# Row maxima handed over by half units, with the causal mask of the row scores moved from VectorE to TensorE

## The chip, the cores and the metric

The kernel runs on one core of a Trainium2 chip. Its time is the device time of one launch in microseconds (us). The engines are TensorE (PE in the trace; its weight loads are PEld), VectorE (DVE), ScalarE (ACT), GpSimd (POOL) and SyncE (SP), which issues nearly all DMAs. Each engine runs its own list of instructions in order, and semaphores tie the lists together. Products land in PSUM, eight banks of 512 columns.

## The reference

The input is `x`, 4 batches of 1024 tokens of 128 features. Two blocks follow each other, each with a residual:

```
x = x + ln(attention0(ln(x)))          # causal, 16 query heads of 8, 4 key heads, a LayerNorm and Wo inside
x = x + ln(ffn(ln(x)))
ffn(s):  y = ln1(s + attention1(s))    # 16 heads of 8, not causal
         z = sum over the top 2 of 8 experts of gate * (relu(y W1 + b1) W2 + b2)
         return ln2(y + z)
```

A softmax needs each row's maximum before its exponentials. The causal one covers keys up to the query's own place.

## The kernel before

**Units and steps.** An attention is cut into units of one batch and 4 heads: 16 causal units (`a = 0`) and 16 full ones (`a = 1`), in the order of `ORDER`. A unit has 12 steps (causal) or 16 (full), one for each pair of a chunk `c` of 512 queries and a tile `kt` of 128 keys that it needs; there are 448 steps in all. All engines walk over the same program steps `t` from `FIRST` to `END`.

**What happens in a step.** In step `t` TensorE makes the transposed scores of step `t + 1` (`scores`, line 509, keys on partitions; on the diagonal two products `lower` and `upper`, line 516, add the mask), then ScalarE exponentiates them (`exps`), and TensorE multiplies step `t - 1`'s exponentials with the values (`values`, line 533, eight instructions to a step). The maximum enters those scores as three further rows of the query operand, so it has to be known before. For that TensorE makes the scores a second time, `LEAD` = 22 steps earlier and with queries on partitions (`row_pair`, line 493), four rows of up to 512 keys to a step, and VectorE takes the maximum of each (`row_max`): a plain reduction (line 686) off the diagonal; on the diagonal an operation that adds the mask `causal` and reduces in one (line 683), with a read of its accumulator behind it.

**The handover of the maxima.** When a unit's last row is done (step `ROWS_END[u]`), VectorE merges the two halves (line 690). POOL splits the result into three bf16 parts (`split`, lines 964 to 967). Two steps later TensorE transposes them (`maxima`, line 478), the first thing it does in that step, waiting for the split; VectorE copies them out (line 673), SP stores them to DRAM and, a step later, loads them into the query operand.

**What lies beside.** The rest of the work is cut into pieces that `Schedule` places on steps: `prep` (LayerNorm, projections, splitting queries and keys in three bf16 parts with the piece "second"), `out` (the end of a causal attention, with LayerNorms `ln1` and `ln2`), `moe` (the same for the full one, with `ln4`, then gates and experts, `ln5`, `ln6`). A "heavy" piece, one with products on TensorE, is at most one to a step until step `LAST - LEAD`, two afterwards. Of a LayerNorm, VectorE takes the statistics (line 697) and POOL does the rest (`normalise`: lines 975 to 985, then lines 991 and 992 for gains or line 1024 for the residual). In its step POOL issues the pieces first and the split after them:

```
for piece in side(t):  ...            # normalise and the others
for u in range(len(ORDER)):
    if ROWS_END[u] == t:
        split(u)
```

In a step VectorE does two row maxima, then the pieces, then the other two row maxima (and the merge behind the last).

**Banks.** Seven PSUM banks are shared by all products; the class `Banks` fixes beforehand which product goes to which, and TensorE waits for the engine that read the last product there.

Of the kernel before, what the change touches and what calls it, by code (L numbers as in the profile page):

```python
# [5 lines left out]
BF16 = mybir.dt.bfloat16  # L6
# [27 lines left out]
LEAD = 22  # L34
# [5 lines left out]
         ((0, 0, range(4)), (0, 1, range(4)), (0, 2, range(3)), (1, 0, range(4)), (0, 2, range(3, 4)),  # L40
# [5 lines left out]

def steps_of(a):
    return [(c, kt) for c in range(NC) for kt in range(NT) if a == 1 or kt * P < (c + 1) * CH]


def rows_of(a):

    out = []
    for qt in range(NT):
# [7 lines left out]
STEPS = [steps_of(a) for a in range(2)]  # L62
ROWSOF = [rows_of(a) for a in range(2)]
BASE = []
AT = []
for u_, (a_, _, _) in enumerate(ORDER):
    BASE.append(len(AT))
    AT += [(u_, s_) for s_ in range(len(STEPS[a_]))]
LAST = len(AT)
ROWS_END = [BASE[u] + len(STEPS[ORDER[u][0]]) - 1 - LEAD for u in range(len(ORDER))]  # L70
# [3 lines left out]
def batch_end(a, b):  # L74
    u = UNIT_NO[(a, b, UPB - 1)]
    return BASE[u] + len(STEPS[a])


def batch_base(a, b):
    return BASE[UNIT_NO[(a, b, 0)]]  # L80


def parity(u):

    return sum(ORDER[v][0] == ORDER[u][0] for v in range(u)) % 2


class Schedule:
# [59 lines left out]
    def out(self, b, t):  # L148
        t = self.outputs("out", b, t)
        self.put(("out", b, "ln1"), t, False)  # L150
        t = self.put(("out", b, "yt"), t + 4)
        t = self.put(("out", b, "w", 0), t + 2)
        t = self.put(("out", b, "w", 1), t + 1)
        return self.put(("out", b, "ln2"), t, False)

    def front(self, b, t):
# [4 lines left out]
        self.put(("moe", b, "ln4"), t, False)  # L161
# [87 lines left out]

def width_of(t):  # L250

    u, s = AT[t]
    a = ORDER[u][0]
    c, kt = STEPS[a][s]
    return CH - (max(0, kt * P - c * CH) if a == 0 else 0)
# [3 lines left out]
for t_ in range(FIRST, END):  # L259
    for u_ in range(len(ORDER)):  # L260
        if ROWS_END[u_] + 2 == t_:
            banks.product(("max", u_), "vector", 1, MAKING["max"], READING["max"])
    if -LEAD <= t_ < LAST - LEAD:
        u_, s_ = AT[t_ + LEAD]
        for r_ in range(0, 2):
            width_ = ROWSOF[ORDER[u_][0]][4 * s_ + r_][2] / CH
            banks.product(("row", u_, 4 * s_ + r_), "vector", 1, 0.11 * width_, 0.1 + 0.53 * width_)
# [13 lines left out]
    if -LEAD <= t_ < LAST - LEAD:  # L281
        u_, s_ = AT[t_ + LEAD]
        for r_ in range(2, 4):
            width_ = ROWSOF[ORDER[u_][0]][4 * s_ + r_][2] / CH
            banks.product(("row", u_, 4 * s_ + r_), "vector", 1, 0.11 * width_, 0.1 + 0.53 * width_)
# [4 lines left out]
def sandwich(nc, x_d, wq1, bq1, wk1, bk1, wv1, bv1, lng1, lnb1, wo1, bo1,  # L290
# [13 lines left out]
    with ctx:  # L304
# [3 lines left out]
        m_st = dram("m_st", (len(ORDER), NT, 2, MROWS, 2, P), BF16)  # L308
# [22 lines left out]
        causal, masked = sb("causal", [P, CH]), [sb(f"masked{k}", [P, CH], BF16) for k in range(2)]  # L331
# [11 lines left out]
        mx = [[sb(f"mx{a}{k}", [P, NT, 4, 2]) for k in range(2)] for a in range(2)]  # L343
        nm, nm2 = [sb(f"nm{k}", [P, NT * 4]) for k in range(2)], sb("nm2", [P, NT * 4])
        mparts = [sb(f"mparts{k}", [P, NT, 2, MROWS, 2], BF16) for k in range(2)]
        mrow = sb("mrow", [NT * 4 * MROWS, P], BF16)
# [25 lines left out]
        max_loaded = [sem(f"max_loaded{k}") for k in range(QRING)]  # L372
# [72 lines left out]
        def off(a, c, kt):  # L445
            return max(0, kt * P - c * CH) if a == 0 else 0

        def chunk_end(u, s):
            steps = STEPS[ORDER[u][0]]
            return s == len(steps) - 1 or steps[s + 1][0] != steps[s][0]  # L450

        def chunks_ended(t):

            return sum(chunk_end(*AT[i]) for i in range(t + 1))

        ENDED = [chunks_ended(t) for t in range(LAST)]


        def pe_program(pe):
# [15 lines left out]
            def maxima(u):  # L475
                pe.wait_ge(max_split, u + 1)
                bank = new_narrow(("max", u)).bitcast(BF16)
                nc.tensor.transpose(bank[0:NT * 4 * MROWS, 0:P],
                                    mparts[u % 2][:, :, :, :, :].rearrange("p t r m g -> p (t r m g)"),
                                    identb[:, :]).then_inc(vector_ready, 1)  # L480

            def row_pair(t, first):
                u, s = AT[t + LEAD]
                a = ORDER[u][0]
                r = 4 * s + first
                qt, half, width, g, _ = ROWSOF[a][r]
                if r == 0:
                    pe.wait_ge(qk_loaded[u % QRING], 64 * (u // QRING + 1))
                q, k = QB[u % QRING], KB[u % QRING]
                for hp in range(2):  # L490
                    rows = slice(64 * hp, 64 * hp + ROWS)
                    bank = new_narrow(("row", u, r + hp))
                    nc.tensor.matmul(bank[:, 0:width], q[rows, g, qt * P:(qt + 1) * P],  # L493
                                     k[rows, g, half * CH:half * CH + width],
                                     start=True, stop=True).then_inc(vector_ready, 1)

            def scores(t, g):
                u, s = AT[t]
                a = ORDER[u][0]
                c, kt = STEPS[a][s]  # L500
                o = off(a, c, kt)
                if s == 0 and g == 0:
                    pe.wait_ge(max_loaded[u % QRING], 32 * (u // QRING + 1))
# [16 lines left out]
            def values(t):  # L520
                u, s = AT[t]
                a, b, gr = ORDER[u]
                j = PREPS.index((a, b))
                c, kt = STEPS[a][s]
                o = off(a, c, kt)
                if s == 0:
# [4 lines left out]
                for h in range(HG):  # L531
# [4 lines left out]
                                           start=kt == 0, stop=chunk_end(u, s), skip_group_check=True)  # L536
# [96 lines left out]
            for t in range(FIRST, END):  # L633
                for u in range(len(ORDER)):
                    if ROWS_END[u] + 2 == t:
                        maxima(u)
# [21 lines left out]
        def dve_program(dve):  # L658
# [11 lines left out]
            def maxima(u):  # L670
                wait(dve, max_stored, 16 * u)
                bank = ready(("max", u)).bitcast(BF16)
                V.tensor_copy(mrow[:, :], bank[0:NT * 4 * MROWS, 0:P]).then_inc(vector_taken, 1)

            def row_max(u, r):
                a = ORDER[u][0]
                qt, half, width, g, hp = ROWSOF[a][r]
                bank = ready(("row", u, r))
                top = mx[a][parity(u)][:, qt, 2 * hp + g, half:half + 1]
# [542 lines left out]
```

## Time and profile before

| | |
|---|---|
| median of 3 runs | 1577.48 us (1576.12 to 1582.91) |
| the profiled execution | 1580.87 us |
| its span, first to last instruction | 1578.6 us |
| mean granted TensorE clock in it | 0.937 |
| TensorE busy | 1393.6 us (88%) |
| VectorE busy | 1216.7 us (77%) |
| ScalarE busy | 1007.6 us (64%) |
| POOL busy | 374.5 us (24%) |

The clock is the share of full speed that TensorE was granted, whose two levels are 1.2 and 2.4 GHz. Times in the trace count from the first instruction. A busy share is an average over stretches with different limits, so the waits and single stretches say more than these shares.

### The profile page before, as it was taken

How to read it: one execution, taken by the hardware profiler on the slowest of the kernel's cores; microseconds unless marked ns; L12 is line 12 of the kernel's file. 1: busy time of each engine (PE TensorE's matmuls, PEld its weight loads, DVE VectorE, ACT ScalarE, POOL GpSimd, SP SyncE). 2: the span in 40 equal slices, each digit the busy share in tenths (PEclk: the TensorE clock that was granted, in tenths of full speed). 3: DMA queues.
4: the chain of work that ended last, by engine and by line, in shares of the span. 5: the costliest groups of instructions: out<-in, count | busy, mean ns of one | idle time of the engine just before them, and what ended most of it. 6: DMA issues, size and time to landing. Idle time of an engine off the chain costs nothing.

```text
span 1578.6 us, 28016 instructions
## 1 busy us (share of the span) xinstructions
PE 1393.6 (88%) x10140; PEld 523.9 (33%) x10140; DVE 1216.7 (77%) x2972; ACT 1007.6 (64%) x1444; POOL 374.5 (24%) x791
## 2 busy tenths in 40 slices
PE   2578988998999999989999979999999999999495
PEld 1123333333322222322333433433333332344363
DVE  2578888788899999877977858999899998722232
ACT  2127776765778887765787545677877776775131
POOL 5241004402410000321330420133321041021514
PEclk9569999998999999998999988999999998999598
DMA  3633222131131111130131211021201110000000
GB/s 92 166 102 111 44 47 46 40 95 42 26 105 26 26 27 42 32 99 18 23 101 31 48 24 26 7 47 24 92 18 32 38 26 11 6 3 18 15 1 14
DMA packets 61081, 70.68 MB, mean 45 GB/s; under 512 B 18768, under 2 KB 33040, under 8 KB 60944
## 3 DMA queue, kind: packets, MB, share of 16 engines
q1 hardware_dynamic: 60944, 68.90, 17.5%
q8 instruction: 81, 1.33, 0.4%
q14 instruction: 56, 0.46, 0.1%
HBM read 35.97 MB, written 32.77 MB: 44 GB/s over the span
## 4 chain that ended last, share of the span: by engine, by line
PE 64%; DVE 16%; POOL 7%; ACT 5%; issue 4%; DMA 2%; SPq 2%; POOLq 0%; ACTq 0%; DVEq 0%
PE PS L533 20%; PE PS L493 12%; DVE mx L686 10%; PE PS L509 9%; PE PS L618 8%; PE PS L629 8%; ACT PR L868 3%; PE PS L552 2%; DVE bnst L697 2%; PE PS L471 2%; DMA L<-o_st 1%; SPq L1123 1%; DVE masked L683 1%; POOL rstd L983 1%; PE PS L516 1%
## 5 line engine op out<-in xcount | busy, mean ns | idle before, releaser
L686 DVE TENSOR_REDUCE mx<-PS 128x1 f32<-128x512 f32 x1280 | 804.7, 682 | 85.1 <-PE PS L493 82.2
L868 ACT ACTIVATE PR<-PS 128x1024 f32<-128x1024 f32 (+3 forms) x645 | 589.4, 927 | 257.6 <-PE PS L509 158.4
L533 PE MATMUL PS<-PR,vsb 128*32 128x512 f32 (+3 forms) x3584 | 447.4, 572 | 0.0
L493 PE MATMUL PS<-K,Q 48*128 48x512 bf16 (+3 forms) x1792 | 405.1, 376 | 47.9 <-DMA K<-k_st 23.2
L509 PE MATMUL PS<-Q,K 51*128 51x512 bf16 (+3 forms) x1792 | 319.0, 367 | 39.4 <-ACT PR L868 13.9
L493 PEld LDWEIGHTS PS<-K,Q 48*128 48x128 bf16 x1792 | 118.3, 94 | 462.9 <-DVE mx L686 155.7
L683 DVE CUSTOM_DVE_ANT_0 masked<-PS,causal 128x384 bf16<-128x384 f32 (+3 forms) x512 | 224.9, 486 | 59.9 <-PE PS L493 58.2
L870 ACT ACTIVATE PR<-PS 128x512 f32<-128x512 f32 (+3 forms) x251 | 141.6, 564 | 89.2 <-PE PS L509 71.2
L964 POOL CAST mparts<-nm 128x32 bf16<-128x32 f32 x32 | 6.8, 211 | 653.9 <-DVE nm L690 653.8
L813 DVE SCALAR_TENSOR_TENSOR acc<-PS,wt,acc 128x128 f32<-128x128 f32 x256 | 77.8, 345 | 108.1 <-PE PS L629 104.4
L509 PEld LDWEIGHTS PS<-Q,K 51*128 51x128 bf16 x1792 | 89.9, 95 | 213.0 <-DVE mx L686 62.0
L618 PE MATMUL PS<-xTm,w 128*128 128x512 f32 x256 | 146.4, 657 | 3.1 <-DVE acc L813 2.9
L629 PE MATMUL PS<-w,hT 128*128 128x128 f32 x1024 | 146.3, 287 | 0.8 <-ACT hT L934 0.7
L629 PEld LDWEIGHTS PS<-w,hT 128*128 128x128 f32 x1024 | 129.3, 194 | 51.1 <-issue 29.0
L871 ACT ACTIVATE PR<-PS 128x512 f32<-128x512 f32 (+3 forms) x251 | 141.9, 565 | 0.0
L934 ACT ACTIVATE hT<-PS,b 128x512 f32<-128x512 f32 x128 | 88.0, 687 | 70.5 <-PE PS L618 69.7
L533 PEld LDWEIGHTS PS<-PR,vsb 128*32 128x32 f32 x3584 | 71.4, 109 | 116.3 <-issue 111.8
L975 POOL TENSOR_TENSOR nmean<-bnst 128x8 f32<-128x8 f32 (+1 forms) x36 | 7.4, 207 | 378.3 <-DVE bnst L697 378.3
L516 PE MATMUL PS<-lower 64*128 64x128 bf16 x512 | 57.5, 220 | 0.0
L887 ACT COPY xT<-PS 128x1024 f32<-128x1024 f32 x8 | 8.1, 1013 | 77.1 <-PE PS L471 77.1
L516 PE MATMUL PS<-upper 64*128 64x128 bf16 x512 | 56.7, 217 | 0.0
L618 PEld LDWEIGHTS PS<-xTm,w 128*128 128x128 f32 x256 | 40.4, 197 | 33.3 <-issue 13.6
(112 smaller groups left out, 949.6 us busy)
## 6 DMA issues: line engine op xcount, KB each, us to landing
q_st<-part SPq DMA_DIRECT2D x48, 256.0 KB, 3.4
k_st<-part SPq DMA_DIRECT2D x48, 256.0 KB, 4.0
Q<-q_st SPq DMA_DIRECT2D x64, 192.0 KB, 3.6
K<-k_st SPq DMA_DIRECT2D x64, 192.0 KB, 4.6
o_st<-OS SPq DMA_DIRECT2D x256, 18.0 KB
oT<-o_st SPq DMA_DIRECT2D x8, 512.0 KB, 4.6
X<-in_L_attn_x_dram SPq DMA_DIRECT2D x4, 512.0 KB, 5.2
out_dram<-acc SPq DMA_DIRECT2D x8, 256.0 KB, 2.3
```

Of the source, the lines that this page charges most:

```text
L493: nc.tensor.matmul(bank[:, 0:width], q[rows, g, qt * P:(qt + 1) * P], k[rows, g, half * CH:half * CH + width], start=True, stop=True).then ...
L509: ins = nc.tensor.matmul(PS[:, of[hp], o:CH], k[rows, g, kt * P:(kt + 1) * P], q[rows, g, c * CH + o:(c + 1) * CH], start=True, stop=not d ...
L516: ins = nc.tensor.matmul(PS[:, of[hp], o:o + P], part[rows, 0, :], part[rows, 1, :], start=False, stop=part is upper)
L533: ins = nc.tensor.matmul(PS[32 * h:32 * h + 32, AC, o:CH], vsb[j % VRING][:, kt, 9 * head:9 * head + 32], PR[t % PRING][:, h, o:CH], start ...
L618: nc.tensor.matmul(new_narrow(piece), w1_s[:, e, f * P:(f + 1) * P], xTm[b % 2][:, c * CH:(c + 1) * CH], start=True, stop=True).then_inc(s ...
L629: ins = nc.tensor.matmul(bank[:, t * D:(t + 1) * D], hT[m % 2][:, f, tt * P:(tt + 1) * P], w2_s[:, e, f, :], start=f == 0, stop=f == 1)
L683: V.tensor_tensor_reduce(masked[no % 2][:, 0:width], bank[:, 0:width], causal[:, CH - width:CH], -1.0, 3e38, ALU.add, ALU.min, top).then_i ...
L686: V.tensor_reduce(top, bank[:, 0:width], AX.X, ALU.max, negate=True).then_inc(vector_taken, 1)
L868: A.activation(to[:, 2 * g:2 * g + 2, o:CH], PS[:, lo:hi + 1, o:CH], ACT.Exp).then_inc(scalar_taken, 1)
L870: A.activation(to[:, 2 * g, o:CH], PS[:, lo, o:CH], ACT.Exp)
L871: A.activation(to[:, 2 * g + 1, o:CH], PS[:, hi, o:CH], ACT.Exp).then_inc(scalar_taken, 1)
L934: A.activation(hT[m % 2][:, f, :], ready(piece), ACT.Relu, bias=b1_s[:, m % E, f:f + 1]).then_inc(scalar_taken, 1)
```

## The change

1. **Half units.** The maxima are handed over for each chunk of 512 queries of a unit (a "part" `w` of `SUBS`), 64 times in place of 32. `ROWS_END` now has one entry for a part. Where a part has only one half of keys (the first chunk of a causal unit) the maxima go straight to `nm`, and no merge is needed.
2. **Lead.** `LEAD` is 14 in place of 22. The program begins 8 steps later (`FIRST` is -28 in place of -36) and ends at the same step (516).
3. **Mask.** Rows on the diagonal get two more products on TensorE, `lower` and `upper`, onto their last 128 columns; VectorE takes a plain maximum everywhere.
4. **LayerNorms.** `prep`, `out` and `front` place their LayerNorms by the new function `norm`, which moves one to a later step while a part's rows end one or two steps after it.
5. **Order of units.** The four full units of batch 0 start after the first unit of batch 2's causal attention, not after the third.
6. **Opening.** VectorE clears the K buffers after the first LayerNorm's statistics, not before; the key parts of batch 0 are stored from ScalarE's queue (`store_parts(act, j, 1)`).

The core of the diff:

```diff
-LEAD = 22
+LEAD = 14
+MX = NT // NC * 4 * MROWS
...
-         ((0, 0, range(4)), (0, 1, range(4)), (0, 2, range(3)), (1, 0, range(4)), (0, 2, range(3, 4)),
+         ((0, 0, range(4)), (0, 1, range(4)), (0, 2, range(1)), (1, 0, range(4)), (0, 2, range(1, 4)),
...
+SUBS = [(u, c) for u in range(len(ORDER)) for c in range(NC)]
...
-ROWS_END = [BASE[u] + len(STEPS[ORDER[u][0]]) - 1 - LEAD for u in range(len(ORDER))]
+ROWS_END = [BASE[w] + steps_in(w) - 1 - LEAD for w in range(len(SUBS))]
...
+    def norm(self, piece, t):
+
+        while any(end in (t + 1, t + 2) for end in ROWS_END):
+            t += 1
+        return self.put(piece, t, False)
+
     def prep(self, j, t, apart=True):
         gap = lambda k: k if apart else 1
-        self.put(("prep", j, "ln"), t, False)
+        t = self.norm(("prep", j, "ln"), t)
...
         t = self.outputs("out", b, t)
-        self.put(("out", b, "ln1"), t, False)
+        t = self.norm(("out", b, "ln1"), t)
...
-        return self.put(("out", b, "ln2"), t, False)
+        return self.norm(("out", b, "ln2"), t)
...
-        self.put(("moe", b, "ln4"), t, False)
+        t = self.norm(("moe", b, "ln4"), t)
...
+                diagonal = a == 0 and qt // 4 == half
...
+                if diagonal:
+                    for part in (lower, upper):
+                        for hp in range(2):
+                            rows = slice(64 * hp, 64 * hp + 64)
+                            ins = nc.tensor.matmul(bank[hp][:, width - P:width], part[rows, 1, :],
+                                                   part[rows, 0, :], start=False, stop=part is upper)
...
-                if a == 0 and qt // 4 == half:
-                    no = vector_no[("row", u, r)]
-                    wait(dve, vector_taken, no - 1)
-                    V.tensor_tensor_reduce(masked[no % 2][:, 0:width], bank[:, 0:width], causal[:, CH - width:CH], -1.0, 3e38,
-                                           ALU.add, ALU.min, top).then_inc(vector_taken, 1)
+                V.tensor_reduce(top, bank[:, 0:width], AX.X, ALU.max, negate=True).then_inc(vector_taken, 1)
...
+                    if one_half(w):
+                        dve.sem_inc(max_merged, 1)
...
+                    if j == 0:
+                        act.wait_ge(parts_ready, 2)
+                        store_parts(act, j, 1)
...
-                for u in range(len(ORDER)):
-                    if ROWS_END[u] == t:
-                        split(u)
+                for w in range(len(SUBS)):
+                    if ROWS_END[w] == t:
+                        split(w)
```

VectorE's list around the first LayerNorm of the first batch's causal output (`Y` is that output, `PS` a bank, `mx` the maxima by halves) before:

```order
L738 TENSOR_TENSOR Y<-PS,rl 128x512
L697 BN_STATS bnst<-Y 128x6 x8
L683 ISA masked,mx<-PS,causal 128x128
L683 ISA mx 128x1
L683 ISA masked,mx<-PS,causal 128x128
L683 ISA mx 128x1
L686 TENSOR_REDUCE mx<-PS 128x1 x4
```

and after (`nm` is the merged maxima, `mrow` their transposed copy):

```order
L787 TENSOR_TENSOR Y<-PS,rl 128x512
L732 TENSOR_REDUCE mx<-PS 128x1 x8
L746 BN_STATS bnst<-Y 128x6 x8
L732 TENSOR_REDUCE mx<-PS 128x1 x2
L738 TENSOR_REDUCE nm<-mx 128x16
L732 TENSOR_REDUCE nm<-PS 128x1 x4
L718 COPY mrow<-PS 48x128
```

The statistics moved two steps down from the product that makes `Y`, and the end of a part's rows (the merge) now stands two row maxima behind them; the copy of the transposed maxima follows one step of rows later.

TensorE's list at a handover in a causal stretch, before (`Q,K` are the scores, `K,Q` the rows, `PR,vsb` the values):

```order
L478 MATMUL PS<-identb,mparts 96x128
L493 MATMUL PS<-K,Q 128x256 x2
L509 MATMUL PS<-Q,K 128x512 x4
L493 MATMUL PS<-K,Q 128x256 x2
L533 MATMUL PS<-PR,vsb 32x256 x4
```

and after:

```order
L512 MATMUL PS<-identb,mparts 48x128
L529 MATMUL PS<-K,Q 128x256 x2
L538 MATMUL PS<-lower 128x128 x2
L538 MATMUL PS<-upper 128x128 x2
L555 MATMUL PS<-Q,K 128x512 x2
L562 MATMUL PS<-lower 128x128 x2
L562 MATMUL PS<-upper 128x128 x2
```

Each pair of diagonal rows has four instructions behind it that were not there; the transpose of the maxima has half as many rows and stands twice as often in the list.

## Rows read from the trace of the kernel before

**Rows 1.** The page: busy time of each engine, and the chain's shares by engine.
```profile
PE 1393.6 (88%) x10140; PEld 523.9 (33%) x10140; DVE 1216.7 (77%) x2972; ACT 1007.6 (64%) x1444; POOL 374.5 (24%) x791
...
PE 64%; DVE 16%; POOL 7%; ACT 5%; issue 4%; DMA 2%; SPq 2%; POOLq 0%; ACTq 0%; DVEq 0%
```

**Rows 2.** Waits: us in total, times, the longest.
```profile
PEld PS L478 <- POOL mparts L967: 29.0, 19, 8.6
...
PE PS L478 <- POOL mparts L967: 12.7, 3, 7.9
```

**Rows 3.** Timeline, 899 to 918: start, duration, instruction, idle before in brackets.
```profile
906.75 3.45 POOL L985 TENSOR_SCALAR XF<-XF,nmean,rstd 128x128 f32<-128x128 f32 x8
...
912.70 2.34 POOL L992 TENSOR_TENSOR XF<-XF,l1b 128x1024 f32<-128x1024 f32 x1
...
915.88 0.24 POOL L967 TENSOR_TENSOR mparts<-nm,mparts 128x32 bf16<-128x32 f32 x1
...
916.18 0.34 PE L478 MATMUL PS<-identb,mparts 128*96 128x128 bf16 x1 [7.90 <-POOL mparts L967]
```

**Rows 4.** Timeline, 730 to 743, VectorE and TensorE.
```profile
731.70 1.65 DVE L697 BATCH_NORM_STATS2 bnst<-Y 128x6 f32<-128x128 f32 x8
...
741.67 0.34 PE L478 MATMUL PS<-identb,mparts 128*96 128x128 bf16 x1 [2.38 <-POOL mparts L967]
```

**Rows 5.** Stretches, line 533: length, TensorE busy (count), weight loads, clock, DMA share, GB/s.
```profile
881.00:904.00 23.00, 6.18 (x56) 1.10 (x56) 0.99 0.17 35
904.00:927.00 23.00, 3.66 (x32) 0.72 (x32) 0.70 0.02 4
726.00:739.00 13.00, 4.29 (x36) 0.63 (x32) 1.00 0.03 6
739.00:752.00 13.00, 3.30 (x20) 0.36 (x16) 0.74 0.02 5
```

**Rows 6.** Groups by line and form: busy us, mean ns, idle before.
```profile
L686 DVE TENSOR_REDUCE mx<-PS 128x1 f32<-128x512 f32 x1280 | 804.7, 682 | 85.1 <-PE PS L493 82.2
...
L683 DVE DVE_READ_ACCUMULATOR2_ANT mx<- 128x1 f32 x512 | 42.4, 83 | 0.0
...
L673 DVE COPY mrow<-PS 96x128 bf16<-96x128 bf16 x32 | 7.0, 219 | 21.6 <-PE PS L478 21.5
```

**Rows 7.** Timeline, 150 to 160: masked and plain maxima, mask products of the scores.
```profile
155.32 0.69 DVE L683 CUSTOM_DVE_ANT_0 masked<-PS,causal 128x512 bf16<-128x512 f32 x1
...
155.93 0.69 DVE L683 CUSTOM_DVE_ANT_0 masked<-PS,causal 128x512 bf16<-128x512 f32 x1
...
156.59 2.48 DVE L686 TENSOR_REDUCE mx<-PS 128x1 f32<-128x512 f32 x4
...
158.94 0.22 PE L516 MATMUL PS<-lower 64*128 64x128 bf16 x2
...
159.00 0.22 PE L516 MATMUL PS<-upper 64*128 64x128 bf16 x2
...
159.05 0.38 PE L509 MATMUL PS<-Q,K 51*128 51x512 bf16 x2
```

**Rows 8.** Timeline, the opening: first load, first statistics, first rows, first scores.
```profile
0.72 0.45 SPq L1142 DMA_DIRECT2D X<-in_L_attn_x_dram  x1
...
11.84 1.58 DVE L697 BATCH_NORM_STATS2 bnst<-X 128x6 f32<-128x128 f32 x8
...
52.98 2.62 PE L493 MATMUL PS<-K,Q 48*128 48x128 bf16 x13 [21.45 <-DMA K<-k_st]
...
102.69 0.61 PE L509 MATMUL PS<-Q,K 51*128 51x512 bf16 x2 [0.55 <-DVE mx L686]
```

**Rows 9.** The page, DMA issues: count, KB each, median us from issue to landing.
```profile
X<-in_L_attn_x_dram SPq DMA_DIRECT2D x4, 512.0 KB, 5.2
```

**Rows 10.** Stretches of the opening, all engines: PE, PEld, DVE, ACT, POOL, clock, DMA.
```profile
36.00:46.20 10.20, 0.00 (x0) 0.00 (x0) 0.00 (x0) 0.00 (x0) 0.73 (x1) 0.50 0.93 307
...
53.00:83.00 30.00, 22.54 (x85) 8.63 (x85) 27.03 (x99) 8.05 (x11) 12.38 (x26) 0.67 0.47 113
```

More of the change, by code:

```diff
@@ L247, in work, with first_query, rows_at @@
         self.clock[engine] += cost
+def first_query(w, kt):
+    u, c = SUBS[w]
+    return max(0, kt * P - c * CH) if ORDER[u][0] == 0 else 0
 def width_of(t):
[L252 to L255, printed above, removed]
+    return CH - first_query(*AT[t])
+def rows_at(w):
+    u, c = SUBS[w]
+    return ROWSOF[ORDER[u][0]][c]
 banks = Banks()
 for t_ in range(FIRST, END):
[L260 to L262 removed]
+    for w_ in range(len(SUBS)):
+        if ROWS_END[w_] + 2 == t_:
+            banks.product(("max", w_), "vector", 1, MAKING["max"], READING["max"])
     if -LEAD <= t_ < LAST - LEAD:
[L264 removed]
+        w_, s_ = AT[t_ + LEAD]
         for r_ in range(0, 2):
[L266 to L267 removed]
+            width_ = rows_at(w_)[4 * s_ + r_][2] / CH
+            banks.product(("row", w_, 4 * s_ + r_), "vector", 1, 0.11 * width_, 0.1 + 0.53 * width_)
     if -1 <= t_ < LAST - 1:
@@ L281 @@
     if -LEAD <= t_ < LAST - LEAD:
-        u_, s_ = AT[t_ + LEAD]
+        w_, s_ = AT[t_ + LEAD]
         for r_ in range(2, 4):
-            width_ = ROWSOF[ORDER[u_][0]][4 * s_ + r_][2] / CH
-            banks.product(("row", u_, 4 * s_ + r_), "vector", 1, 0.11 * width_, 0.1 + 0.53 * width_)
+            width_ = rows_at(w_)[4 * s_ + r_][2] / CH
+            banks.product(("row", w_, 4 * s_ + r_), "vector", 1, 0.11 * width_, 0.1 + 0.53 * width_)
     if 1 <= t_ <= LAST:
@@ L443, in of_tiles, with part_end, os_stored, store_parts @@
             return slice(n * NT // NC * D, (n + 1) * NT // NC * D)
[L445 to L456, printed above, removed]
+        def part_end(t):
+            w, s = AT[t]
+            return s == steps_in(w) - 1
+        ENDED = [AT[t][0] + part_end(t) for t in range(LAST)]
+        def os_stored(w, k):
+            return 64 * ((w + 2 - k) // 2)
+        def store_parts(eng, j, i):
+            a, b = PREPS[j]
+            st, which = ((q_st[a], QPARTS), (k_st[a], KPARTS))[i]
+            view = st.rearrange("(b u) j c d n -> b c (u j) d n", u=UPB)[b]
+            for c in range(NB):
+                eng.dma_start(view[c], parts[i][which[c]][:, :]).then_inc(parts_stored, 16)
         def pe_program(pe):
@@ L489, in row_pair @@
                 q, k = QB[u % QRING], KB[u % QRING]
+                diagonal = a == 0 and qt // 4 == half
+                bank = []
                 for hp in range(2):
                     rows = slice(64 * hp, 64 * hp + ROWS)
[L492 to L495, printed above, removed]
+                    bank.append(new_narrow(("row", w, r + hp)))
+                    ins = nc.tensor.matmul(bank[hp][:, 0:width], q[rows, g, qt * P:(qt + 1) * P],
+                                           k[rows, g, half * CH:half * CH + width],
+                                           start=True, stop=not diagonal)
+                    if not diagonal:
+                        ins.then_inc(vector_ready, 1)
@@ L497, in scores @@
             def scores(t, g):
-                u, s = AT[t]
+                w, kt = AT[t]
+                u, c = SUBS[w]
                 a = ORDER[u][0]
[L500 to L503, printed above, removed]
+                o = first_query(w, kt)
+                if kt == 0 and g == 0:
+                    pe.wait_ge(max_loaded[w % (QRING * NC)], 32 * (w // (QRING * NC) + 1))
@@ new lines, in maxima, with row_max @@
+            def maxima(w):
+                wait(dve, max_stored, 16 * w)
+                bank = ready(("max", w)).bitcast(BF16)
+                V.tensor_copy(mrow[:, :], bank[0:MX, 0:P]).then_inc(vector_taken, 1)
+            def row_max(w, r):
+                u, c = SUBS[w]
+                a = ORDER[u][0]
+                rows = rows_at(w)
+                qt, half, width, g, hp = rows[r]
+                if r == 0 or (not one_half(w) and r == len(rows) - 1):
+                    wait(dve, max_split, w - 1)
+                bank = ready(("row", w, r))
+                if one_half(w):
+                    top = nm[w % 2][:, qt - 4 * c, 2 * hp + g:2 * hp + g + 1]
+                else:
+                    top = mx[w % 2][:, qt - 4 * c, 2 * hp + g, half:half + 1]
+                V.tensor_reduce(top, bank[:, 0:width], AX.X, ALU.max, negate=True).then_inc(vector_taken, 1)
+                if r == len(rows) - 1:
+                    taken(("row", w, r))
+                    if one_half(w):
+                        dve.sem_inc(max_merged, 1)
+                    else:
+                        V.tensor_reduce(nm[w % 2][:, :, :].rearrange("p t h -> p (t h)"),
+                                        mx[w % 2][:, :, :, :].rearrange("p t h k -> p (t h) k"),
+                                        AX.X, ALU.min).then_inc(max_merged, 1)
@@ L1117, in store_parts @@
[L1117 to L1123 removed]
+                    sp.dma_start(o_st[a][UPB * b + g][h, :, c * CH:(c + 1) * CH], OS[w % 2][32 * h:32 * h + HD + 1, :]
+                                 ).then_inc(o_stored[w % 2], 16)
```

218 lines of the change are left out of this document (100 added, 118 removed).

## The prediction

> **What bounds the kernel now.** I read the page first, for the busy shares and the chain that ended last: TensorE is busy 88% and VectorE 77%, and the chain gives TensorE 64% and VectorE 16% [rows 1]. No single engine bounds it: the two hand PSUM banks to each other, and a stand of one is soon a stand of both. Then the list of waits, searched for the part of the program that the change moves, the handover of the row maxima: POOL's last split operation held TensorE in 19 weight loads, 29.0 us in all, and in three of them the product itself stood, 12.7 us together [rows 2]. Then the timeline around these three. The dearest is whole in [rows 3]: POOL normalises a LayerNorm's eight tiles (906.75, 3.45) and then multiplies and adds the gains (last pass 912.70, 2.34), and only then does the split queued behind it run (its last operation at 915.88); TensorE had stood 7.90 us. The second [rows 4] is a LayerNorm without gains: statistics at 731.70, TensorE's stand 2.38. The third is what is left of the 12.7: 2.4.
>
> What a stand costs is not the stand alone. I counted products of the values (line 533, eight to a step) in stretches of equal length beside these waits: 56 and then 32 in 23 us, 36 and then 20 in 13 us [rows 5]. So three steps of 3.29 us were lost for 7.90, 9.9 us, and two steps of 2.9 us for 2.38, 5.8 us. The surplus, 2.0 and 3.4, goes into a restart in which TensorE's granted clock is 0.70 and 0.74 of full speed, a mixture of its two levels, where the stretch before had 0.99 and 1.00.
>
> **The change, part by part.** Durations are of the profiled execution, 1580.87 us with a span of 1578.6; the median of the runs is 3.4 us below it, and I take that off at the end.
>
> *LayerNorms beside the handover.* This decides it. With 64 handovers for 32, a handover falls beside almost every LayerNorm, and the new rule `norm` pushes a LayerNorm forward while a part's rows end one or two steps after it. Where it stops is often the very step in which rows end. There POOL's loop issues the LayerNorm before the split, so the whole normalisation stands ahead of the split, and TensorE asks for it two steps later. In the order of VectorE, the statistics of the first batch's output now have two row maxima and the merge behind them, where before six steps of rows lay there. By the plan's steps this holds for four plain LayerNorms after the opening (`ln1` of `out` 0, 2 and 3, and `ln` of `prep` 3), two `ln2` (`out` 2 and 3), two `ln4` (batches 0 and 1) and one `ln6`; an `ln5` has rows ending one step later, and four "second" pieces (two POOL passes each) stand in the step of an end.
>
> The two waits of [rows 3] and [rows 4] had their rows end one step after the LayerNorm's step. In the same step TensorE arrives one step sooner, so the wait is longer by a step of some 2.9 us [rows 5]. Plain: 2.38 + 2.9 = 5.3. `ln2` has one more whole-batch pass, priced as the gain's 2.34 of [rows 3]: 7.6. `ln4`: 7.90 + 2.9 = 10.8. `ln6` handles half the tiles, so half of the 3.45 us of normalising operations of [rows 3] goes and half a pass comes: some 4. `ln5` at one step's distance 2, the "second" pieces 1 each (from 0 to 2.4, the smallest LayerNorm wait). 4 x 5.3 + 2 x 7.6 + 2 x 10.8 + 4 + 2 + 4 = 68. In seven of them the product in front of the statistics now runs an earlier step, which brings them forward by about one 512-wide VectorE pass of 0.68 [rows 6]: -5. The ten LayerNorm waits have the restart's surplus, 2.7 on average: +27. That is 90. The three old waits go: 9.9 + 5.8 + (2.4 + 2.7) = 21. Net +69.
>
> *Causal mask on TensorE.* 512 diagonal rows, in 256 pairs, get two mask products each. The same products in the scores start two pairs within 0.11 us (158.94, 159.00, and 159.05 for the score product behind them, [rows 7]), so 256 x 0.11 = 28 us of TensorE if every one is on the path. VectorE loses the accumulator read behind each masked operation, 83 ns busy [rows 6], which looks like 0.08 a row; but the read lies under the next operation: masked 512-wide rows start 0.61 apart (155.32, 155.93), and four plain ones take 2.48, so (2.48 - 0.68) / 3 = 0.60 apart [rows 7]. 512 x 0.01 to 0.02 is 5 to 10 us. The narrower plain maxima stand nowhere in the trace; I price them at the same saving. The Trainium skill, VectorE: DVE Perf Modes, section "Two Vector instructions with no wait between them", counts an operation that writes out its accumulator as two instructions. By that count 512 x 0.083 = 42 us would leave VectorE and this term would be -7 + 18; the starts in the trace speak for the small saving. Bounds: +28 (TensorE everywhere the bound) and -10 (VectorE everywhere). I weigh them by the chain's shares: 0.64 x 28 - 0.16 x 10 = +16.
>
> *Twice the handovers.* 32 more transposes and copies of the transposed maxima on VectorE, 0.22 each [rows 6]: 7 us; merges rise from 32 to 48 but each is half as long, which I set at 0. Where TensorE is the bound the copy is hidden. Between 0 and 7, taken 5. The load of the maxima is issued four steps ahead of its scores, as the full units had it before, so I price it at nothing; if that cover is gone it costs the missing part of a DMA, and TensorE's scores queue behind it.
>
> *Opening.* The statistics of the first batch began at 11.84, behind 8 us of memsets; the first load was issued at 0.72 and by the page takes 5.2, the median of four [rows 8, 9], so they can begin at 5.9: -5.9. The key parts of batch 0 are now issued by ScalarE beside SP's query parts. Between 36 and 46.2 us, while they move, the DMA engines are 0.93 busy [rows 10], so little is left to gain: 0 (at most 2, the query parts' head start).
> Rows now lead by 14 steps. From the first row product (52.98) to the first scores (102.69) are 49.7 us for 21 steps [rows 8]; the first 13 of them fill the stretch from 53 to 83, 30 us, in which VectorE is busy 27.0 [rows 10]. Thirteen are left. Two value projections leave that stretch (-2) and the first handover's wait, now behind the second batch's LayerNorm, grows by some 3: 31 in place of 49.7, -18.7. The projections come back after it: +2. Together -22.6.
>
> *End.* Eight steps of rows move from the lead to beside the last scores, where TensorE is the bound: four 512-wide products are 0.44 us a step by the pace of the mask products: +3 (0 to 4).
>
> Sum: 69 + 16 + 5 - 22.6 + 3 = +70. 1580.9 + 70 - 3.4 = 1648 us, 4.5% slower.
>
> **Rivals.**
> *VectorE is the true bound and TensorE has time to spare.* Then waits and masks lie in TensorE's slack: waits net 0, masks -10, handovers 5, opening -22.6, end 3: -25, 1553 us. For it: VectorE is 77% busy. Against it: the lost steps in [rows 5]; VectorE has at most seven banks of rows in front of it. It decides if a wait is shorter than that backlog, some 2 us; mine are 4 to 11.
> *The waits are half as long*, because TensorE itself reaches the handover later: 45 - 21 = 24 in place of 69, 1603 us. For it: TensorE stood only in 3 of 32 handovers before. Against: in two of these the arithmetic of the queue gives the stand.
> *Each wait costs more in clock.* If TensorE stays at the 1.2 GHz level so long after each that the restart costs 5.5 and not 2.7 us, +28: 1676 us. For it: the waits come closer together than before; against: the stretches ahead of the two waits are at 0.99 and 1.00, so it does rise again [rows 5].
> *The first stretch hides nothing:* the shorter lead makes the first scores wait for their maxima, and the opening gains 6 and not 22: 1665 us.
>
> **How the numbers follow.** Forecast 0.57 with its own range of 1625 to 1670; half waits 0.20; more clock 0.10; opening 0.05; VectorE the bound 0.08. The range, 1598 to 1678, takes in half waits and more clock, and leaves out the first rival and the tails. A difference under 0.5% can't be told from none here. Faster 0.07 and same 0.01 from the first rival, same 0.02 from the low end of the half waits; slower 0.90.
>
> **What would show it.** Right: TensorE's wait for POOL's split rises from 29.0 us to 70 or more, with stands of 4 to 11 us at the nine places; the granted clock falls below 0.92; the first scores come near 78 us; plain maxima 512 wide stay near 0.68. Wrong: if that wait stays under 35 us the first or second rival holds; if the mask products stand in TensorE's chain with over 28 us, or if scores wait for a DMA of the maxima, I have missed a price.

## The result, and the profile after

The changed kernel takes 1646.49 us in the median of 4 runs (1645.28 to 1647.09), the kernel before 1579.49 beside it: a ratio of 1.0423 (95% interval 1.0396 to 1.045). 1648 was forecast. The profiled execution took 1646.29 us with a span of 1644.5.

The page, busy times and the chain that ended last, first by engine, then by line:

```profile
PE 1418.9 (86%) x11196; PEld 559.9 (34%) x11196; DVE 1226.8 (75%) x2504; ACT 1008.8 (61%) x1448; POOL 400.2 (24%) x917
...
PE 64%; DVE 19%; POOL 9%; issue 3%; ACT 3%; DMA 2%; ACTq 0%; SPq 0%; POOLq 0%; DVEq 0%
PE PS L578 19%; DVE mx L732 12%; PE PS L529 12%; PE PS L555 9%; PE PS L674 7%; PE PS L663 7%; DVE nm L732 2%; PE PS L597 2%; DVE bnst L746 2%; PE PS L538 1%; POOL rstd L1033 1%; ACT PR L913 1%; PE PS L505 1%; PE PS L562 1%; DMA L<-o_st 1%
```

Against [rows 1], busy times rise by 25 us on TensorE and 10 on VectorE, and the span by 66. So most of the loss is no added work: it is time in which both stand. POOL, busy a quarter of the time, has 9% of the chain and not 7%. The waits at the handover (engine, what it waited with, for whom; us, times, longest):

```profile
PEld PS L512 <- POOL mparts L1016: 108.4, 35, 12.0
PE PS L512 <- POOL mparts L1016: 82.7, 16, 11.3
DVE mrow L718 <- PE PS L512: 79.4, 28, 9.7
```

In [rows 2] the same two lines had 29.0 and 12.7. TensorE's transpose of the maxima waits for POOL's split, and VectorE's copy for the transpose: 82.7 and 79.4, nearly the same time twice. One of the sixteen stands, around `ln2` of batch 2's causal output (timeline: start, duration, instruction, idle before in brackets):

```profile
755.00 1.64 DVE L746 BATCH_NORM_STATS2 bnst<-Y 128x6 f32<-128x128 f32 x8
...
758.37 0.19 DVE L738 TENSOR_REDUCE nm<-mx 128x16 f32<-128x32 f32 x1
...
760.36 3.48 POOL L1035 TENSOR_SCALAR Y<-Y,nmean,rstd 128x128 f32<-128x128 f32 x8
763.92 2.34 POOL L1074 TENSOR_TENSOR X<-X,Y 128x1024 f32<-128x1024 f32 x1
766.20 0.20 POOL L1013 CAST mparts<-nm 128x16 bf16<-128x16 f32 x1
...
767.06 0.22 POOL L1016 TENSOR_TENSOR mparts<-nm,mparts 128x16 bf16<-128x16 f32 x1
767.34 0.30 PE L512 MATMUL PS<-identb,mparts 128*48 128x128 bf16 x1 [7.41 <-POOL mparts L1016]
...
767.74 0.22 DVE L718 COPY mrow<-PS 48x128 bf16<-48x128 bf16 x1 [6.79 <-PE PS L512]
```

The merged maxima are there at 758.56. POOL could split them in 1.1 us, but has begun the LayerNorm at 756.71, right behind its statistics, and starts the split at 766.20. This is [rows 3] in a step where the rows end in the LayerNorm's own step. The products of the values in two stretches, before and behind the split (length, TensorE busy with their count, weight loads, clock, DMA share, GB/s):

```profile
736.00:760.00 24.00, 8.48 (x64) 1.10 (x56) 0.99 0.19 37
760.00:784.00 24.00, 5.13 (x32) 0.68 (x32) 0.79 0.01 2
```

As in [rows 5], a step has eight of them: 8 steps, then 4. The clock falls from 0.99 to 0.79 of the 2.4 GHz level.

The groups by form that answer to [rows 6], with the new mask products (busy us, mean ns, idle before):

```profile
L732 DVE TENSOR_REDUCE mx<-PS 128x1 f32<-128x512 f32 x1344 | 847.3, 684 | 94.8 <-PE PS L529 87.3 <-PE PS L538 1.9 <-DVE nm L732 0.4
...
L538 PE MATMUL PS<-lower 64*128 64x128 bf16 x512 | 67.4, 231 | 0.0
L538 PE MATMUL PS<-upper 64*128 64x128 bf16 x512 | 66.3, 227 | 0.0
...
L718 DVE COPY mrow<-PS 48x128 bf16<-48x128 bf16 x64 | 13.7, 214 | 80.8 <-PE PS L512 79.4 <-PE PS L538 1.1 <-PE PS L529 0.3
```

And the opening, against [rows 8]: first statistics, first rows, first handover, first scores (timeline):

```profile
4.93 1.64 DVE L746 BATCH_NORM_STATS2 bnst<-X 128x6 f32<-128x128 f32 x8 [4.93 <-DMA X<-in_L_attn_x_dram]
...
46.35 0.29 PE L529 MATMUL PS<-K,Q 48*128 48x128 bf16 x2 [20.80 <-DMA K<-k_st]
...
62.06 0.30 PE L512 MATMUL PS<-identb,mparts 128*48 128x128 bf16 x1 [10.10 <-POOL mparts L1016]
...
79.18 0.38 PE L555 MATMUL PS<-Q,K 51*128 51x512 bf16 x2
```

Statistics 6.9 us earlier, first scores at 79.18 in place of 102.69.

To see where a kernel's time lies I cut each profiled execution in three by the products of the values: until the last of step 0's eight ends ("opening"), from there to the end of step 447's ("middle"), and the rest ("end"):

| us | opening | middle | end |
|---|---|---|---|
| before | 114.5 | 1340.0 | 124.1 |
| changed | 87.7 | 1430.0 | 126.7 |

### The profile page after: what moved, and what is told of

It reads as the page before. It is cut to its first block, busy times and chain, and to the rows that moved or that the text cites. A ratio compares the mean times of both kernels' runs of the same rounds, so it can differ in the third digit from the quotient of the medians.

```text
span 1644.5 us, 29549 instructions
## 1 busy us (share of the span) xinstructions
PE 1418.9 (86%) x11196; PEld 559.9 (34%) x11196; DVE 1226.8 (75%) x2504; ACT 1008.8 (61%) x1448; POOL 400.2 (24%) x917
## 4 chain that ended last, share of the span: by engine, by line
PE 64%; DVE 19%; POOL 9%; issue 3%; ACT 3%; DMA 2%; ACTq 0%; SPq 0%; POOLq 0%; DVEq 0%
PE PS L578 19%; DVE mx L732 12%; PE PS L529 12%; PE PS L555 9%; PE PS L674 7%; PE PS L663 7%; DVE nm L732 2%; PE PS L597 2%; DVE bnst L746 2%; PE PS L538 1%; POOL rstd L1033 1%; ACT PR L913 1%; PE PS L505 1%; PE PS L562 1%; DMA L<-o_st 1%
## 5 line engine op out<-in xcount | busy, mean ns | idle before, releaser
L732 DVE TENSOR_REDUCE mx<-PS 128x1 f32<-128x512 f32 (+3 forms) x1536 | 917.4, 650 | 109.4 <-PE PS L529 87.3
L529 PE MATMUL PS<-K,Q 48*128 48x512 bf16 (+3 forms) x1792 | 396.1, 375 | 40.0 <-DMA K<-k_st 20.8
L555 PE MATMUL PS<-Q,K 51*128 51x512 bf16 (+3 forms) x1792 | 324.5, 373 | 36.8 <-ACT PR L913 11.8
L1013 POOL CAST mparts<-nm 128x16 bf16<-128x16 f32 x64 | 13.1, 204 | 705.9 <-DVE nm L738 604.0
L732 DVE TENSOR_REDUCE nm<-PS 128x1 f32<-128x128 f32 (+3 forms) x256 | 111.3, 485 | 51.7 <-PE PS L538 50.6
L512 PE MATMUL PS<-identb,mparts 128*48 128x128 bf16 x64 | 15.9, 248 | 82.7 <-POOL mparts L1016 82.7
L718 DVE COPY mrow<-PS 48x128 bf16<-48x128 bf16 x64 | 13.7, 214 | 80.8 <-PE PS L512 79.4
L538 PE MATMUL PS<-lower 64*128 64x128 bf16 x512 | 67.4, 231 | 0.0
L538 PE MATMUL PS<-upper 64*128 64x128 bf16 x512 | 66.3, 227 | 0.0
```

The lines of the kernel that those rows point to most:

```text
L529: ins = nc.tensor.matmul(bank[hp][:, 0:width], q[rows, g, qt * P:(qt + 1) * P], k[rows, g, half * CH:half * CH + width], start=True, stop= ...
L538: ins = nc.tensor.matmul(bank[hp][:, width - P:width], part[rows, 1, :], part[rows, 0, :], start=False, stop=part is upper)
L555: ins = nc.tensor.matmul(PS[:, of[hp], o:CH], k[rows, g, kt * P:(kt + 1) * P], q[rows, g, c * CH + o:(c + 1) * CH], start=True, stop=not d ...
L732: V.tensor_reduce(top, bank[:, 0:width], AX.X, ALU.max, negate=True).then_inc(vector_taken, 1)
```

## The experiments

All ratios are to the kernel before, run beside each on the same chip; 1% is 15.8 us.

**e1: the split ahead of the pieces.**

```diff
             for t in range(FIRST, END):
+                for w in range(len(SUBS)):
+                    if ROWS_END[w] == t:
+                        split(w)
                 for piece in side(t):
...
-                for w in range(len(SUBS)):
-                    if ROWS_END[w] == t:
-                        split(w)
```

> The changed kernel with one edit: in POOL's step the split of the maxima stands ahead of the pieces, so ahead of a LayerNorm of the same step. Theory (the LayerNorms beside the handover cost the 90 us): TensorE's stands at the handover, 82.7 us in the changed kernel, fall under 10, the restarts behind them (2 to 3 us each) go too, and the time falls by 75 to 95 to 1550 to 1570. Rival 1 (VectorE's rows set the pace and the stands only hold time that comes anyway): the stands fall as much, but waits of TensorE for VectorE grow by most of it, 1610 to 1646. Rival 2 (the mask and the twofold handovers make the loss): 1625 to 1646.

Measured: 1572.74 us (10 runs), ratio 0.9965 (0.9939 to 0.999). The difference to the changed kernel's ratio is 4.6%, 72 us, a little under the 75 to 95 expected: one loop moved up in POOL's list takes back the whole loss. The waits of TensorE, and the same `ln2` as above in the timeline:

```profile
PEld PS L512 <- POOL mparts L1016: 33.0, 31, 4.4
...
PE PS L505 <- POOL XH L1035: 23.1, 4, 14.0
...
PE PS L512 <- POOL mparts L1016: 10.7, 6, 3.9
```

```profile
719.61 1.64 DVE L746 BATCH_NORM_STATS2 bnst<-Y 128x6 f32<-128x128 f32 x8
722.98 0.19 DVE L738 TENSOR_REDUCE nm<-mx 128x16 f32<-128x32 f32 x1
723.24 0.20 POOL L1013 CAST mparts<-nm 128x16 bf16<-128x16 f32 x1 [18.45 <-DVE nm L738]
...
724.11 0.22 POOL L1016 TENSOR_TENSOR mparts<-nm,mparts 128x16 bf16<-128x16 f32 x1
...
724.46 0.24 PE L512 MATMUL PS<-identb,mparts 128*48 128x128 bf16 x1
...
727.92 3.45 POOL L1035 TENSOR_SCALAR Y<-Y,nmean,rstd 128x128 f32<-128x128 f32 x8
731.45 2.36 POOL L1074 TENSOR_TENSOR X<-X,Y 128x1024 f32<-128x1024 f32 x1
```

The split starts 0.07 us after the merge, the transpose no longer stands (no bracket), and the LayerNorm's result is still early enough. Of the sixteen stands 72.0 us went. Rival 1 falls, since no other wait took their place, and rival 2 falls with the time. A little comes back where a LayerNorm's result is late: the transposes of the projections (line 505) stand 23.1 us for it, 14.0 in the changed kernel, the 9.1 more in three new stands.

**e2 and e3: the mask, in both directions.** e2 is the changed kernel with the mask on VectorE, e3 the kernel before with the mask on TensorE.

```diff
+                diagonal = a == 0 and qt // 4 == half
...
+                if diagonal:
+                    for part in (lower, upper):
...
-                if a == 0 and qt // 4 == half:
+                if False:
                     no = vector_no[("row", u, r)]
```

That is e3; e2 goes the other way in the changed kernel:

```diff
-                diagonal = a == 0 and qt // 4 == half
+                diagonal = False
...
+                if a == 0 and qt // 4 == half:
+                    V.tensor_tensor_reduce(masked[no % 2][:, 0:width], bank[:, 0:width], causal[:, CH - width:CH], -1.0, 3e38,
+                                           ALU.add, ALU.min, top).then_inc(vector_taken, 1)
+                else:
                     V.tensor_reduce(top, bank[:, 0:width], AX.X, ALU.max, negate=True).then_inc(vector_taken, 1)
```

> The changed kernel with the mask of the row scores back on VectorE (masked maxima, no mask products for the rows on TensorE), all else as changed. By the prediction's term, +16 for the mask on TensorE, it runs at 1630; by the bounds, 28 us of TensorE all on the path gives 1618, and 10 us of VectorE all on the path gives 1656. The light steps of causal rows, 2.49 us by the median in the changed kernel and 2.14 in the one before, would come back to 2.14 if the mask products make that difference.

> The kernel before with the mask of the row scores moved to TensorE and plain maxima on VectorE, and nothing else of the change. The prediction's term gives +16: 1595. Bounds: +28 (1608) if every mask product is on the path, -10 (1570) if VectorE is the bound everywhere. A third reading, from the changed kernel's light steps in causal rows (2.49 for 2.14 us), gives 0.35 for each of some 130 light and heavy causal steps, +45: 1625.

Measured: e2 1634.84 us, ratio 1.0371 (1.033 to 1.0413), so 0.5% or 8 us below the changed kernel, with intervals that overlap; e3 1582.42, ratio 1.0042 (1.0027 to 1.0056), 6.6 us. By e3 the mask on TensorE costs 6.6 us (4 to 9 by its interval), where +16 was forecast. In e3's groups the new products are busy as long as after the change:

```profile
L698 DVE TENSOR_REDUCE mx<-PS 128x1 f32<-128x512 f32 x1408 | 884.5, 683 | 83.8 <-PE PS L495 73.9 <-PE PS L504 6.2
L504 PE MATMUL PS<-lower 64*128 64x128 bf16 x512 | 68.7, 227 | 0.0
L504 PE MATMUL PS<-upper 64*128 64x128 bf16 x512 | 67.6, 223 | 0.0
```

The third reading, 0.35 us for each causal step, falls too: the light steps of causal rows went from 2.14 to 2.21 us in e3. And in e2, without the mask products, they stay at 2.49 us and do not come back to 2.14, so something else makes them longer in the changed kernel.

**e4: the kernel before with the split ahead.** The edit of e1, in the kernel before.

> The kernel before with the split ahead of the pieces in POOL's step, nothing else. Its three waits had rows end one step after the LayerNorm's step, so the LayerNorm still stands ahead of the split: theory: the waits stay (12.7 us of stands), the time is the same within 3 us, 1576 to 1583. Rival (any nearness of a split to a LayerNorm costs, whichever comes first): the LayerNorms that fall in the very step of a split would now be late by it, and the time rises by 2 to 10 us.

Measured: 1575.64 us, ratio 0.9987 (0.9968 to 1.0007): no difference, as the theory has it. What counts is which of the two POOL reaches first, so e1's edit alone does nothing for a LayerNorm that stands a step ahead.

**e5 and e6: the lead, on top of e1.**

```diff
-LEAD = 14
+LEAD = 22
```

(18 in e6)

> The changed kernel with the split ahead of the pieces (e1) and with the lead at 22 steps, as the kernel before had it, in place of 14. Theory: the shorter lead has two sides. Eight lead steps come back into the opening, by the prediction's own term +18.7; and beside each causal unit the rows stand again 10 and not 2 steps around from the scores, so that the light steps of causal rows fall from 2.49 us to the 2.2 of e3 (in the sums of medians of a unit's 12 steps 28.1 to 27.3, some 12 such units: -10). With 3 us of the end back: 1572.7 + 18.7 - 10 - 3 = 1578 (1572 to 1584). Rival: where the rows stand beside the scores does not matter, and the lead is worth its steps in the opening alone: 1588 to 1593.

> The same with the lead at 18. Four lead steps more than e1: +9.4 by the opening alone, 1582. Theory of the two sides: at 18 the narrowest rows of a causal unit (its first four steps) stand beside the widest scores and the widest rows beside narrow scores, so the causal steps gain at least as much as at 22: 1568 to 1576. Rival (the place of rows beside scores does not matter): 1578 to 1585.

Measured: e5 1598.67 us, ratio 1.0146 (1.0106 to 1.0186); e6 1605.91, ratio 1.0182 (1.0152 to 1.0211). Both are slower than either theory said. The opening does what the lead says (87.9 us at lead 14, 97.2 at 18, 107.9 at 22), but the middle, 1356.4 in e1, is 1378.1 at 18 and 1363.4 at 22. My theory of rows beside scores fell: the light causal steps, 2.49 us in e1, came back to 2.24 at 22, so it is the lead that sets them, but the sum did not gain by it. Each lead sets anew on which steps the ends of rows, the pieces and the units meet; why 18 is the worst stays open.

**e7: each handover's transpose and copy twice.**

```diff
+                nc.tensor.transpose(bank[0:MX, 0:P], ..., identb[:, :])
                 nc.tensor.transpose(bank[0:MX, 0:P], ...
+                V.tensor_copy(mrow2[:, :], bank[0:MX, 0:P])
                 V.tensor_copy(mrow[:, :], bank[0:MX, 0:P]).then_inc(vector_taken, 1)
```

> e1 with every handover's transpose on TensorE and every copy of it on VectorE made twice (the second copy goes to a buffer that nothing reads): 64 more of each, twice as many as the change added. By the prediction's price, 5 us for 32 (0 to 7): +10 (0 to 14), 1583 (1573 to 1587). Rival, each handover is a full round between the two engines that nothing hides: 0.25 and 0.22 us one behind the other, +30: 1603.

Measured: 1579.61 us, ratio 1.0026 (1.0006 to 1.0047), 0.6% or 10 us above e1 for 64 more of each (7 by the medians alone). That is near the priced 5 for 32.

**e8: e1 without the rule `norm`.**

```diff
     def norm(self, piece, t):
 
-        while any(end in (t + 1, t + 2) for end in ROWS_END):
-            t += 1
         return self.put(piece, t, False)
```

> e1 without the rule that moves LayerNorms (norm places them as the kernel before did, in the step that the plan asks for). Theory: with the split ahead of a LayerNorm of its own step, the rule that lands them in that step is right again; without it some LayerNorms stand one or two steps ahead of an end of rows, as the two dear waits of the kernel before did, and each such costs 3 to 8 us: 1580 to 1600, with TensorE's stands at the handover at 25 us or more (10.7 in e1). Rival: the rule only makes LayerNorms late, and without it the stands of the transposes behind them (23.1 us for the first norm's results in e1, 14.0 of them in the opening) shrink: 1560 to 1570.

Measured: 1588.49 us, ratio 1.0073 (1.0045 to 1.0101), 17 us slower than e1. The waits:

```profile
PEld PS L510 <- POOL mparts L1014: 48.8, 29, 9.5
PE PS L510 <- POOL mparts L1014: 28.0, 9, 8.8
```

28.0 us of stands for 10.7: the LayerNorms are back one or two steps ahead of the ends, with the split behind them in POOL's list. So the rule is right for a POOL that splits first. In the changed kernel it moved LayerNorms to a step where they did more harm: one step ahead of an end, in e8, the two `ln4` cost stands of 8.84 and 7.65 us and `out` 2's `ln1` 2.44; in the step of the end, in the changed kernel, 11.32, 9.59 and 5.18. That is 1.9 to 2.7 us more, where the prediction had a step of 2.9.

**e9: what the kernel before gains from both.** Whole units, lead 22 and the mask on VectorE stay; the rule `norm`, the split ahead and the later clearing of the K buffers come in.

```diff
-        self.put(("moe", b, "ln4"), t, False)
+        t = self.norm(("moe", b, "ln4"), t)
...
+                for u in range(len(ORDER)):
+                    if ROWS_END[u] == t:
+                        split(u)
                 for piece in side(t):
```

> The kernel before (whole units, lead 22, mask on VectorE, old order) with three small edits: the split ahead of the pieces in POOL's step, the rule norm for its LayerNorms (by the plan it moves three of them into or out of the step of an end: out 2 ln1, batch 1 ln4 and out 3 ln1), and the K buffers cleared after the first statistics. The prediction's own terms: the three old waits are worth 21, the earlier statistics 5.9: 1577 - 27 = 1550 (1545 to 1556). Rival (the old waits only held time that comes back as late LayerNorm results, as 10 us of it did in e1): -16, 1561. If the old waits are worth nothing: 1571.

Measured: 1558.19 us, ratio 0.9867 (0.9821 to 0.9912): 21 us faster than before (14 to 28 by the interval), the fastest kernel of the study; the theory had 27, its rival 16. Its profiled execution took 1545.09 us, 13 us under the median of its runs. Steps 234 and 286, which held the waits of [rows 4] and [rows 3], took 8.52 and 12.76 us before and take 3.78 and 3.14. That is 4.7 and 9.6, where the prediction had 5.8 and 9.9. The third wait's step fell from 6.32 to 3.51, 2.8 for the 5.1 priced. The opening is 105.1 us in place of 114.5.

**e10 and e11: e1 with the mask back on VectorE, and e1 with the old order of units.** The edits are that of e2, and

```diff
-         ((0, 0, range(4)), (0, 1, range(4)), (0, 2, range(1)), (1, 0, range(4)), (0, 2, range(1, 4)),
+         ((0, 0, range(4)), (0, 1, range(4)), (0, 2, range(3)), (1, 0, range(4)), (0, 2, range(3, 4)),
```

> e1 with the mask of the row scores back on VectorE. In the changed kernel the same edit gained 11.6 us, in the kernel before the opposite one cost 5.6. If the mask's price is TensorE's and holds wherever the rows are: 1572.7 - 6 to - 12 = 1561 to 1567, and the light steps of causal rows come from 2.49 back to 2.2. Rival: with TensorE's stands gone VectorE is nearer to being the bound and the mask on VectorE costs: 1573 to 1580.

> e1 with the order of units of the kernel before (the full units of batch 0 after the third unit of batch 2's causal attention). It asks where e1's remainder lies: between the first and the last values e1 takes 1356.4 us, the kernel before with only the mask moved 1340.9, though e1 has no long stand at a handover. If the new order makes it: 1557 to 1562. Rival (the order is not it, but the half units with the short lead): 1568 to 1578.

Measured: e10 1565.21 us, ratio 0.9926 (0.9898 to 0.9954), so 6 us for the mask again, though the two intervals overlap a little; the light causal steps stay at 2.49 us here too, against the expectation. e11 1581.37, ratio 1.0028 (1.0009 to 1.0048): the old order is 10 us slower at this lead, so the new order is no cause of the loss.

**e12: half units alone, on e9.** Written as the changed kernel with the edits of e1, e2 and e11 (split ahead, mask on VectorE, old order), and with lead 22:

```diff
-LEAD = 14
+LEAD = 22
...
-                diagonal = a == 0 and qt // 4 == half
+                diagonal = False
```

> The kernel of e9 with its handovers by half units: in terms of the changed kernel, the split ahead of the pieces, lead 22, the old order of units and the mask on VectorE (and the key parts of batch 0 still from ScalarE). Against e9, in the ratio to the same kernel before, only the half units are new. The prediction's term for twice the handovers, +5 (0 to 7), gives 1563 (1558 to 1565); with e7's measure of a transpose and a copy, 3.5 for 32, 1562. Rival: the half units cost more than their transposes and copies (a merge, a split and a wait of TensorE and VectorE for each other 32 times more), as e1's 1356 us between first and last values against e3's 1341 suggest, +15 to +25: 1573 to 1583.

Measured: 1578.03 us (11 runs), ratio 1.0007 (0.999 to 1.0025), 1.4% or 22 us above e9 (14 to 30 by the two intervals), where the prediction had 5. The handover's waits in e9, then in e12:

```profile
PEld PS L484 <- POOL mparts L974: 16.6, 18, 2.6
...
PE PS L484 <- POOL mparts L974: 1.1, 2, 0.8
```

```profile
PEld PS L513 <- POOL mparts L1023: 33.9, 28, 4.5
...
PE PS L513 <- POOL mparts L1023: 13.3, 8, 4.0
```

12 us of stands come with the half units, 8.2 of them in the first three handovers, in an opening that is as long as e9's (105.8 and 105.1 us) and hides them. In the middle no single wait carries the rest, but the added time has a place. The two profiled executions differ by 34 us there, 12 more than the ratios say, as e9's lies under its median. I took the step of each transpose with the step on either side. Around the 30 handovers behind the opening that e9 does not have, these steps take 286.2 us in e12, and the same steps 264.5 in e9: 21.7 more, 0.44 at the median one and 6.5 at one of them. Around the 31 that both kernels have they take 262.9 and 257.6, with no difference at the median. Against the kernel before, whose profiled execution is as long as e12's, the new ones still take 18 us more. So most of the cost lies in the steps around the added handovers. Their 32 transposes and copies are 5 of the 22 by e7; which part of a handover makes the other 17 (the merge, the split, the wait of the engines for each other, or the pieces and banks that move for it) stays open.

## Why the prediction came out

**The sum.** In ratios, one edit or two at a time: before 1, waits removed and K buffers cleared later 0.9867 (-21 us), half units 1.0007 (+22), mask on TensorE and new order at lead 22 1.0146 (+22), lead 14 0.9965 (-29), LayerNorms ahead of the split 1.0423 (+72). The loss is what the last step adds, as the prediction had it; the terms beside it were less well priced. Without the new stands the prediction's own terms come to -20 us (16 + 5 - 22.6 + 3 - 21), and e1 shows -5.5; the stands were priced at 90, and 72 came back. The two errors nearly cancel: that the LayerNorms ahead of the split make the loss was foreseen, that 1648 meets 1646.49 is luck.

**LayerNorms beside the handover (net +69): right in cause, and stand by stand.** The bracket at each transpose, beside its price:

| pieces | price, us | stands, us |
|---|---|---|
| plain (`out` 0, 2, 3 `ln1`; `prep` 3 `ln`) | 5.3 each | 6.52, 5.18, 5.03, 6.57 |
| `ln2` (`out` 2, 3) | 7.6 each | 7.41, 7.54 |
| `ln4` (batches 0, 1) | 10.8 each | 11.32, 9.59 |
| `ln6` | 4 | 3.47 |
| `ln5` | 2 | 2.77 |
| four "second" | 1 each | 1.73, 2.25, 0.78, 0.69 |
| sum | 68 | 70.9 |

The other 11.9 of the 82.7 lie in the opening, 10.10 of them at the first handover, and cost nothing: in e1 that stand is 3.93 and the opening is as long (87.9 and 87.7). The -5 for earlier statistics did not show. **The restart was mis-sized:** the nine dear steps took 105.2 us, the same nine in e1 30.8. That is 74.4 for 60.3 of stands fewer, a surplus of 14.1 or 1.6 each, not 2.7. Removing the waits also gave some 9 us to late LayerNorm results. So the gross 90 was 72. The three old waits were worth 12 us (e9's 21 less the 9.4 of its shorter opening) to 17 (by the three steps that held them), and not 21: net 55 to 60.

**Mask (+16): about half or less.** 6.6 us in e3. The price of 28 us for TensorE was the step that failed: with the mask products TensorE is busy 1405.4 us for 1393.6 in e3, 11.8 longer, and 9 to 19 in the other two pairs (e10 and e1, e2 and the changed kernel). VectorE is busy 0.5 us less in e3 (1216.2 for 1216.7) and 3.5 less in the others, where 5 to 10 were priced. With 11.8 and 0.5 the weighing by the chain's shares would have given 7.5, so nothing here speaks against it. Why TensorE's busy time rises by less than 28 is not shown; a part may be that it is granted more clock with these products (last section). The Trainium skill (VectorE: DVE Perf Modes, "Two Vector instructions with no wait between them") counts an operation that also writes out its accumulator as two instructions. The estimate made from that count had 42 us leave VectorE; the 0.5 to 3.5 us of these runs show no such gain.

**Twice the handovers (+5): the step that missed most.** 22 in e12. The transposes and copies were priced about right (e7); that an added handover costs more than these two operations in the steps around it was not priced at all.

**Opening (-22.6): -26.8.** All but the lead gave 6.6 (114.5 to 107.9 in e5) for 5.9, the eight lead steps 20.0 for 18.7 less 2. With the mask on VectorE the first part is larger, 9 us (105.1 in e9, 105.8 in e12). That the lead also changes the middle (7 us from e5 to e1) was not foreseen. **End (+3):** 2.6. **Order of units:** not priced, worth -10 at lead 14 (e11). At lead 22 order and mask together cost 22 (e5 against e12), of which the mask elsewhere is 6; the order alone was not run there. So these terms do not simply add up: each holds for the lead at which it was measured.

**What would show it:** the wait rose to 108.4 us, the stands are at the nine places with 3.5 to 11.3, first scores at 79 for 78, plain maxima at 684 ns. The clock fell to 0.928 and not below 0.92: the forecast had only the stands in mind, and the mask products raised it (e2, the same kernel without them, is at 0.920; last section). No scores waited for the load of their maxima, and the mask products have 1% of the chain, below the 28 us.

**Rivals.** VectorE as the bound (1553) is out: e1 gave back 72 us for 72.0 us of stands fewer. Half waits (1603) and more clock (1676) are out by the table and the surplus. The first stretch that hides nothing (1665) is out too: the opening gained 26.8 us and not 6, and no scores wait for their maxima's load.

## What to carry to other kernels

When an edit multiplies handovers through an engine with an ordered queue, list what is queued ahead of each in its own step: nine stands were priced from two seen before to within 1.3 us each, by the steps between and the passes in the queue. Then look for the edit that removes the cause: a rule that keeps long work away from a handover is only as good as the order inside one step, and one loop moved up in POOL's list was worth 72 us here, while the long work had time to spare. Price a part that shifts a static plan by running it alone, since its own operations (10 us for 64) may be the smaller part of its cost (22 us for 32), and then look where the added time lies: here in the steps around the added handovers.

## What the runs showed of the hardware that was not expected

The mean granted clock moves with the mask products, not only with the stands. It is given here as the mean over the runs of each kernel (of the kernel before, the 24 runs beside e3):

| mask of the row scores on | VectorE | TensorE |
|---|---|---|
| the kernel before / e3 | 0.940 | 0.948 |
| e2 / the changed kernel | 0.919 | 0.927 |
| e10 / e1 | 0.943 | 0.952 |

With more products 0.008 to 0.009 more of full speed is granted, in three pairs whose stands at the handover are nearly alike (12.7 and 14.9 us, 82.7 twice, 9.2 and 10.7). From the changed kernel to e1, with the stands gone, it rises by 0.025. Against that a stand of 3.5 to 11 us cost only 1.6 us above itself in its own step.
